# Moving a routed layer's expert products and gathers from a block of their own into the attention's written-out order

## The edit

The up, turn and down steps of layer 1's experts and the gathers become steps of the attention's list at given beats (counted from the start of layer 1, not from the last image): the five turns at beats 45 to 47, all eight ups at 48, one down in each of 49 to 56, one gather in each of 60 to 67. The turns, ups and downs take banks 0 and 1 from `a.pj`; the rings of `m1` go. `a.last` and the split of the list at the last maximum go, and with them the drain ahead of the block. Two waits are added: ACT's copy of the first turned slots waits for image 1's last scores, the first gather for all stores and for image 2's last scores. SP issues the stores in the order of the list, between the last sets of rows. The Silus stay on ACT behind the last value and ahead of the tail.

```diff
-         send=(22, 29, 31, 32, 35, 35, 36, 39), down=(23, 23, 25, 27, 27, 28, 31, 32),
+         send=(22, 29, 31, 32, 35, 35, 36, 39),
+         turn1=(45, 45, 46, 46, 47), up1=(48,) * 8, down=(49, 50, 51, 52, 53, 54, 55, 56),
+         fetch=(60, 61, 62, 63, 64, 65, 66, 67),
...
-            for e, beat in enumerate(c["down"]):
-                put((BATCH - 1) * beats + c["exps"] + beat - 20, "down", e)
+            for kind in ("turn1", "up1", "down", "fetch"):
+                for k, beat in enumerate(c.get(kind, ())):
+                    put(beat, kind, k)
...
-            a.steps, a.last, a.tail = steps[done:start], steps[start:rest], steps[rest:]
+            a.steps, a.tail = steps[done:rest], steps[rest:]
...
+                elif kind in ("turn1", "up1"):
+                    a.pj.plan_both((kind, w), "act")
+                elif kind == "down":
+                    for part in range(2):
+                        a.pj.plan_both((kind, w, part), "dve")
...
             # SP
-            maximum_rows(attns[1], range(TILES - 3, TILES))
-            for e in range(E1):
-                for c, (at, n) in enumerate(DN1):
-                    sp.wait_ge(*m1.dn.emptied((e, c)))
-                    row = e * CAPACITY + at
-                    sp.dma_start(y1_slots_d[row:row + n, :], ys1[0:n, e % 2, c, :]).then_inc(ys1_stored[e % 2], 16)
+            a1 = attns[1]
+            for kind, w in a1.steps:
+                if kind == "rows" and a1.shares * w[0] + w[1] >= TILES - 3:
+                    maximum_rows(a1, (a1.shares * w[0] + w[1],))
+                elif kind == "down":
+                    for c, (at, n) in enumerate(DN1):
+                        sp.wait_ge(*a1.pj.emptied(("down", w, c)))
+                        row = w * CAPACITY + at
+                        sp.dma_start(y1_slots_d[row:row + n, :], ys1[0:n, w % 2, c, :]).then_inc(ys1_stored[w % 2], 16)
...
             # PE
+            def slots_turned(a, g):
+                if g == 0:
+                    pe.wait_ge(xs1_loaded, 16)
+                key = ("turn1", g)
+                a.pj.wait_free(pe, key)
+                for u in range(2):
+                    for k in range(KD):
+                        mm = nc.tensor.transpose(a.pj.bank(key)[:, (2 * k + u) * P:(2 * k + u + 1) * P],
+                                                 xs1[:, 2 * g + u, k * P:(k + 1) * P], ident)
+                mm.then_inc(a.pj.full, 1)
+            def up_one(a, e):
+                if e == 0:
+                    pe.wait_ge(ld["f1"], 32)
+                key = ("up1", e)
+                a.pj.wait_free(pe, key)
+                pe.wait_ge(*a.pj.emptied(("turn1", ((e + 1) * CAPACITY - 1) // (2 * P))))
+                ...
-            for a, experts in ((attns[0], experts0), (attns[1], experts1)):
-                attention(a, a.steps)
-                for ring, keys in ((a.s, "s"), (a.st, "st"), (a.po, "po")):
-                    ring.wait_drained(pe, a.started[keys])
-                experts()
-            attention(attns[1], attns[1].last + attns[1].tail)
+            a0, a1 = attns
+            attention(a0, a0.steps)
+            for ring in (a0.s, a0.st, a0.po):
+                ring.wait_drained(pe)
+            experts0()
+            attention(a1, a1.steps + a1.tail)
...
             # ACT
+                    elif kind == "turn1":
+                        if w == 0:
+                            act.wait_ge(a.st.full, a.st.at[(1, a.units - 1, 2)] + 1)
+                        a.pj.wait_full(act, (kind, w))
+                        copy(xs1T[:, :, 2 * w * P:2 * (w + 1) * P],
+                             a.pj.bank((kind, w))[:, :].rearrange("p (k t) -> p k t", k=KD)).then_inc(a.pj.free["act"], 1)
+                    elif kind == "up1":
+                        a.pj.wait_full(act, (kind, w))
+                        nc.scalar.activation(gelT[:, w, :, :], a.pj.bank((kind, w))[:, 0:F1 // P * CAPACITY]
+                                             .rearrange("p (m t) -> p m t", t=CAPACITY), ACT.Gelu)\
+                            .then_inc(a.pj.free["act"], 1)
...
             # POOL
+                    elif kind == "fetch":
+                        if w == 0:
+                            for k in range(2):
+                                pool.wait_ge(ys1_stored[k], 16 * E1)
+                            pool.wait_ge(a.st.full, a.st.at[(2, a.units - 1, 2)] + 1)
+                        fetch(y1_slots_d, slot1_out[:, w:w + 1], y_back1[:, w, :], back1[w])
...
-            attention(attns[1], attns[1].steps + attns[1].last + attns[1].tail)
-            for k in range(2):
-                pool.wait_ge(ys1_stored[k], 16 * E1)
-            for i in range(TILES):
-                fetch(y1_slots_d, slot1_out[:, i:i + 1], y_back1[:, i, :], back1[i])
+            attention(attns[1], attns[1].steps + attns[1].tail)
```

More of the change, by code:

```diff
@@ L68 @@
          logits=(39, 40), choose=(43, 44, 44, 49, 49, 53, 53), ranks=(52, 52, 58, 62, 67, 68, 68, 71, 72),
-         send=(75, 75, 79, 80, 83, 83, 93, 96), down=()),
+         send=(75, 75, 79, 80, 83, 83, 93, 96)),
     dict(x=(0, 5, 10, 13), settle=(),
@@ L579, in program @@
         m1 = Stage()
-        m1.xt = Ring(banks[2:4], sem("m1_xt_full"), act=sem("m1_xt_free"))
-        m1.up = Ring(banks[4:6], sem("m1_up_full"), act=sem("m1_up_free"))
-        m1.dn = Ring(banks[2:4], sem("m1_dn_full"), dve=sem("m1_dn_free"))
         m1.g, m1.x = sem("m1_g"), sem("m1_x")
         DN1 = ((0, P), (P, CAPACITY - P))
-        for g in range(SLOT_TILES1 // 2):
-            m1.xt.plan_both(g, "act")
-        for e in range(E1):
-            m1.up.plan_both(e, "act")
-            for c in range(2):
-                m1.dn.plan_both((e, c), "dve")
         block = ctx.enter_context(nc.Block())
@@ L881, in ranks, with down @@
                 mm.then_inc(a.pj.full, 1)
-            def down(e):
+            def slots_turned(a, g):
[14 more added lines that the diff above has]
+                pe.wait_ge(*a.pj.emptied(("turn1", ((e + 1) * CAPACITY - 1) // (2 * P))))
+                for m in range(F1 // P):
+                    for k in range(KD):
+                        mm = nc.tensor.matmul(a.pj.bank(key)[:, m * CAPACITY:(m + 1) * CAPACITY],
+                                              f1a[:, e, k, m * P:(m + 1) * P],
+                                              xs1T[:, k, e * CAPACITY:(e + 1) * CAPACITY],
+                                              start=(k == 0), stop=(k == KD - 1))
+                mm.then_inc(a.pj.full, 1)
+            def down(a, e):
+                pe.wait_ge(*a.pj.emptied(("up1", e)))
                 for c, (at, n) in enumerate(DN1):
-                    m1.dn.wait_free(pe, (e, c))
+                    key = ("down", e, c)
+                    a.pj.wait_free(pe, key)
                     for f in range(2):
-                        mm = nc.tensor.matmul(m1.dn.bank((e, c))[0:n, 0:D], gelT[:, e, f, at:at + n],
+                        mm = nc.tensor.matmul(a.pj.bank(key)[0:n, 0:D], gelT[:, e, f, at:at + n],
                                               f1b[:, e, f, :], start=(f == 0), stop=(f == 1))
-                        if f == 1:
-                            mm.then_inc(m1.dn.full, 1)
+                    mm.then_inc(a.pj.full, 1)
             def attention(a, steps):
@@ L906, in attention @@
                         rows(a, *w)
+                    elif kind == "turn1":
+                        slots_turned(a, w)
+                    elif kind == "up1":
+                        up_one(a, w)
                     elif kind == "down":
-                        down(w)
+                        down(a, w)
                     elif kind == "value":
@@ L988, in experts0 @@
                     ring.wait_drained(pe)
[L990 to L1016, removed]
-            pe.wait_ge(ld["ident"], 16)
-            for a, experts in ((attns[0], experts0), (attns[1], experts1)):
-                attention(a, a.steps)
-                for ring, keys in ((a.s, "s"), (a.st, "st"), (a.po, "po")):
-                    ring.wait_drained(pe, a.started[keys])
-                experts()
-            attention(attns[1], attns[1].last + attns[1].tail)
+            pe.wait_ge(ld["ident"], 16)
+            a0, a1 = attns
[4 more added lines that the diff above has]
+            attention(a1, a1.steps + a1.tail)
         @block.scalar
@@ L1132, in _ @@
             attention(attns[1], attns[1].steps)
[L1133 to L1144, removed]
             for i in range(TILES):
@@ L1641, in settle, with rows_out @@
                     link(nc.vector.scalar_tensor_tensor(out=lam_rows, in0=odd, scalar=lam, in1=even, op0=ALU.mult, op1=ALU.add))
-            def rows_out(e):
+            def rows_out(a, e):
                 for c, (at, n) in enumerate(DN1):
-                    m1.dn.wait_full(dve, (e, c))
+                    key = ("down", e, c)
+                    a.pj.wait_full(dve, key)
                     if e >= 2:
```

(6 more changed lines are left out.)

3 lines of the change are left out of this document (2 added, 1 removed).

## The program it belongs to

```
x = L0_attn_x
xn = layernorm(x)
s = L0_attn(xn); g = silu(L0_ffn(xn)); x = x + s * g
xn = layernorm(x)
s = L1_attn(xn)              # 16 heads of 16, causal, rotary
g = silu(L1_ffn(xn)); return x + s * g

def L1_ffn(tokens):          # 1024 tokens, 8 experts, top 1, capacity 160
    probs = softmax(tokens @ gate.T); expert = argmax
    rank  = position of the token among those of its expert; kept if rank < 160
    hmid  = gelu(slots[e] @ w1[e])             # 160 x 256 by 256 x 256
    out_e = hmid @ w2[e]
    return probs[expert] * out_e[rank]         # 0 for a token not kept
```

## Where the time went without the edit

| | us |
|---|---|
| median of 3 runs (lowest, highest) | 560.18 (558.44, 562.69) |
| the profiled execution's time | 561.81 |
| its span, first to last instruction | 560.0 |
| PE busy | 469.0 (84%) |
| DVE busy | 357.3 (64%) |
| ACT busy | 244.0 (44%) |
| POOL busy | 201.3 (36%) |
| mean granted clock of TensorE | 0.927 |

### Its profile

How to read it: one execution, slowest core, us unless ns; L and a number is a source line. 1 busy time by engine, 2 the same in 40 slices (tenths; PEclk the granted TensorE clock), 3 DMA queues, 4 the chain that set the end, 5 groups by cost and what they waited for, 6 DMA issues and landing times.

```text
span 560.0 us, 11368 instructions
## 1 busy us (share of the span) xinstructions
PE 469.0 (84%) x4080; PEld 323.8 (58%) x4080; DVE 357.3 (64%) x887; ACT 244.0 (44%) x459; POOL 201.3 (36%) x276
## 2 busy tenths in 40 slices
PE   3377799889999997799999997877888888789961
PEld 1264576556566663477776775465665656567640
DVE  3878738998988774245422348878877777741435
ACT  1043545366386655633343322234153544654312
POOL 2441310353677424013000067227345574520324
PEclk9769979998999999999999999977679898999995
DMA  8850006404420100423332262007000013000204
GB/s 273 265 183 1 2 3 235 141 18 111 126 76 4 42 2 3 133 67 104 105 104 76 66 195 78 2 0 298 4 2 11 18 43 106 3 3 2 72 23 150
DMA packets 28831, 44.11 MB, mean 79 GB/s; under 512 B 5729, under 2 KB 25057, under 8 KB 27489
## 3 DMA queue, kind: packets, MB, share of 16 engines
q1 hardware_dynamic: 26473, 37.09, 20.7%
q0 software_dynamic: 2304, 6.29, 3.5%
HBM read 28.13 MB, written 14.94 MB: 77 GB/s over the span
## 4 chain that ended last, share of the span: by engine, by line
PE 60%; DVE 24%; issue 5%; POOL 4%; ACT 4%; DMA 2%; POOLq 0%; SPq 0%; DVEq 0%; ACTq 0%
PE bank L943 9%; PE bank L965 6%; PE bank L749 6%; PE bank L838 5%; PE bank L737 5%; DVE work L1441 5%; PE bank L845 4%; PE bank L773 4%; PE bank L866 3%; PE bank L769 3%; PE bank L888 3%; PE bank L797 2%; ACT work L1030 2%; PE bank L794 2%; PE bank L950 2%
## 5 line engine op out<-in xcount | busy, mean ns | idle before, releaser
L1030 ACT ACTIVATE work<-bank 96x1024 bf16<-96x1024 bf16 (+5 forms) x187 | 107.6, 587 | 114.7 <-PE bank L749 47.8
L1441 DVE TENSOR_REDUCE work<-bank 128x4 f32<-128x512 f32 (+1 forms) x144 | 96.7, 686 | 41.4 <-PE bank L773 39.1
L1072 ACT ACTIVATE work<-bank 128x512 f32<-128x512 f32 x144 | 83.8, 597 | 72.0 <-PE bank L797 41.4
L749 PE MATMUL bank<-identb,work 128*96 128x128 bf16 x576 | 51.5, 245 | 21.1 <-DVE work L1369 8.7
L1198 POOL COPY work<-work 128x1024 bf16<-128x1024 bf16 (+1 forms) x16 | 19.5, 1218 | 116.4 <-DVE work L1425 116.4
L749 PEld LDWEIGHTS bank<-identb,work 128*96 128x96 bf16 x576 | 45.8, 144 | 25.7 <-issue 18.2
L737 PE MATMUL bank<-wqkv,xnT 128*128 128x512 f32 (+1 forms) x128 | 53.3, 548 | 3.6 <-ACT xnT L1030 1.5
L769 PE MATMUL bank<-neg_ts,identb 128*128 128x512 bf16 (+1 forms) x144 | 47.1, 327 | 7.9 <-DVE work L1441 6.3
L1748 DVE TENSOR_TENSOR work<-work,bank 128x176 f32<-128x176 f32 x47 | 15.8, 336 | 59.4 <-ACT work L1125 59.1
L965 PE MATMUL bank<-moe,work 88*128 (+1 forms) x188 | 50.7, 395 | 0.0
L845 PE MATMUL bank<-work,cst 128*32 128x256 f32 (+1 forms) x768 | 50.0, 330 | 0.0
(11 more groups left out here) (204 smaller groups left out, 846.1 us busy)
## 6 DMA issues: line engine op xcount, KB each, us to landing
moe<-w_in SPq DMA_DIRECT2D x9, 1056.0 KB, 6.7
x_slots<-wo SPq DMA_DIRECT2D x41, 128.0 KB, 1.9
work<-x_slots SPq DMA_DIRECT2D x31, 128.0 KB, 2.2
y_slots<-work SPq DMA_DIRECT2D x31, 128.0 KB, 1.7
moe<-f1a_in SPq DMA_DIRECT2D x1, 2048.0 KB, 8.8
moe<-f1b_in SPq DMA_DIRECT2D x1, 2048.0 KB, 13.3
moe<-x_slots SPq DMA_DIRECT2D x1, 1280.0 KB, 6.0
work<-x_in SPq DMA_DIRECT2D x4, 256.0 KB, 5.8
```

What stands on the lines that cost most here:

```text
L749: mm = nc.tensor.transpose(bfv(a.pj.bank(key))[0:STACK, u, :], stack[:, 8 * g + u].rearrange("p s d -> p (s d)"), identb[:, :])
L1030: return nc.scalar.activation(dst, src, ACT.Copy)
L1072: nc.scalar.activation(pT[at % 6], a.st.bank(w)[:, :], ACT.Exp, scale=SCALE)\
L1441: nc.vector.tensor_reduce(here[:, first:first + len(ms), half], a.s.bank((b, q))[:, :].rearrange("p (m s) -> p m s", s=n), AX_X, ALU.max, ...
```

## Forecast, written ahead of the run

TensorE bounds the beats and last batch, then a chain with the gathers bounds the end. 6.4 us saved at the end less 4.1 lost in the last batch gives -2.3, so 557.9 us from 560.18, range 551.5 to 562.5.

## Measured

The kernel now needs 0.6% less time.

| | before | changed |
|---|---|---|
| median of 20 runs each, us | 562.5 | 558.6 |
| ratio, with its 95% interval | | 0.994 (0.9915 to 0.9971) |
| profiled execution: time, span | 561.81, 560.0 | 556.27, 554.5 |
| PE, DVE, ACT, POOL busy | 469.0, 357.3, 244.0, 201.3 | 462.5, 357.1, 243.3, 201.6 |

The change makes the kernel 0.6% faster, 3.2 us, where 0.4% (2.3 us) had been forecast: less than the 1% that was to count as a change, though its interval leaves 1 out. The ratio is taken over the fast runs alone, so it is not the quotient of the two medians, which lie 3.9 apart. The forecast of 557.9 was counted from a median of three runs (560.18), so it is its difference to the kernel before that can be compared, and not the 558.6.

What follows compares the result with a forecast made beforehand.

Steps and rivals of the forecast that it cites:

- Step 1, TensorE's work moves ahead: Beats 45 to 56: 27.5 us of moved work, 2.0 of holes filled, 0.6 of new waits; last down ends at 522.6.
- C: Start of exponential scores before the first slot turn; as rival, all 3.5 us of holes filled, 555.0 us, chance 0.13.
- Step 1, the rows at no cost: Stores in SP's queue around the last two sets of rows: TensorE uses rows four beats later, so no delay.
- T: The end of the last down product, forecast at 522.6 us.
- Step 2, POOL bounds the last batch: Last batch: gathers and cuts alternate on POOL's in-order queue; last values end at 543.7, 4.1 us later than before.
- The clock's term: Last values: 0.8 us added, between 0 and 1.5, for TensorE's lower granted clock after standing about 3.4 us.
- Step 3, the end: After the last values: no wait for gathers, DVE's own chain is next; 14.0 us against 20.4, 6.4 saved.
- The Trainium skill's rule on DVE starving POOL's DMAs: Gathers beside attention would cost more, as VectorE copies lock the descriptor port; forecast found little of it in the trace.
- A: Rival, last batch: POOL doesn't bound it, last values end at T + 15, 551.8 us on the median; chance 0.17.
- B: Rival, last batch: gathers on POOL dearer beside the attention, seven adding 0.55 us each, 561.8 us; chance 0.09.
- D: Rival, moved work in beats 45 to 56: no hole filled, 2.5 us of new waits, 561.8 us; chance 0.11.

Runs made afterwards that it cites:

- run 3: The changed kernel with all five turns of the slots at beat 45, ahead of the turned parts; ratio to the kernel before 0.9938.
- run 1: The changed kernel with all eight gathers moved behind the last product (beat 73); ratio to the kernel before 1.0025.
- run 2: The changed kernel with gathers at beats 60, 61, 63, four behind the last cut and one behind the last product; ratio to the kernel before 0.9915.
- run 5: The changed kernel with two downs at beats 59, 60 and gathers at 62, 64, 66, three at 68, two at 73; ratio to the kernel before 0.9867.
- run 6: The changed kernel with the last two downs at beats 59 and 60 and all gathers behind the last product; ratio to the kernel before 0.9952.
- Run 7: The changed kernel with the last two downs at beats 59 and 60 and all eight gathers ahead of the last cut; ratio to the kernel before 0.9970.
- run 4: The changed kernel with downs back at their old beats 59 to 68 and gathers behind the last product; ratio to the kernel before 0.9929.

## Looking back

### Why the prediction was right, point by point

- **Step 1, TensorE's work moves ahead: right in sum, by errors that cancel, and that is luck.** The last down ended at 48.1 for 47.6. The hole before the maxima's parts shrank from 1.50 to 0.36 and that before the second parts to nothing, as worked out. But the new waits in beats 45 to 48 were 2.5 us (2.2 for the parts' and turns' copies, 0.3 for the table load), where I had put 0.6 within 0 to 2.5. In return 3.1 us of the old holes were filled where I had put 2.0, and the moved work took about 27.2 for 27.5 (TensorE was busy for 45.3 us from C to the last down's end, and for 18.1 without that work in the kernel before). These are the waits of TensorE there in the kernel before, 3.5 in all, of which 0.4 is left:

```profile
PE bank L813 <- DVE work L1455: 2.2, 2, 1.5
PE bank L769 <- DVE work L1441: 0.5, 2, 0.4
PE bank L769 <- ACT moe L1030: 0.5, 1, 0.5
PE bank L749 <- ACT moe L1030: 0.3, 1, 0.3
```

  The reason that I gave, banks shared with ScalarE's copies, is what the waits name, and run 3 shows that the order of the turns doesn't matter to them.
- **Step 1, the rows at no cost: wrong.** "TensorE uses the rows four beats later, so nothing" took beats at the length that they had with downs among them. Without downs those four beats are 3 us, the rows' way takes longer, and TensorE stood for 2.11. SP's stores, of which that sentence spoke, were indeed no hindrance. The pause did not decide here, as POOL was later still, but it was the next bound: runs 1 and 2 came out 2 to 3 us slower than expected for it, and runs 5 and 6 show it by covering it.
- **Step 2, POOL bounds the last batch: right.** First gather at T + 5.1 (T + 5.5 forecast), 13.0 us from there to the last cut's end (13.3), last values 20.9 behind T (21.1). Run 7 shows that POOL does it alone. TensorE waited for a cut ahead of the last value only, and not ahead of the last two as forecast. The clock's term was put at 0.8 between 0 and 1.5 and measured 1.3: the last values ran from 537.47 to 540.26, 2.8 us for 1.5.
- **Step 3, the end: right.** 14.2 for 14.0, though DVE's first tile took 1.7 us for 0.9 beside POOL's product.
- **The Trainium skill's rule on DVE starving POOL's DMAs** played no part: the eight gathers took 944 to 1029 ns in the midst of the attention, against 946 to 1073 almost alone. It wasn't put to much of a test, as DVE was busy for only 1.23 of the 13.0 us in which seven of them ran.
- **Rivals.** A fell (the cuts did not wait for ScalarE), and its price was wrong as well: without POOL's gathers the last values ended at T + 18.1, not T + 15, so even at best A would have been some 3 us and not 6. B fell: 0.95 us a gather. D was right about the waits (2.5 us), and C nearly about the holes (3.1 of 3.5 filled); all of TensorE's waits up to the last down were 2.9 us, just below the 3 that was to speak for D.
- What the forecast did not see, since it took the change as a whole: the downs' move is what bares both bounds, and the move of turns and ups alone gives as much as all of it (run 4).

### What to carry to other kernels

A piece of work that fills its engine is also the cover of everything slow that runs beside it: before moving it, list what its stretch was hiding (here a chain of small DMAs and an in-order queue of cuts) and give each a time without it. When two bounds lie side by side, taking away either shows little, so test them together as well as alone, and leave as much of the filler behind as the longest hidden chain is long. Spread slow issues on an in-order queue over the places where it has time (before, behind and after what others wait for), rather than one per step: three, three and two gathers cost 0.9 us at the last values, eight in a row 7.

### What was not expected of the hardware

A pause of 2.4 us of TensorE (run 1, 529.9 to 532.4) was enough for the granted clock to be 0.55 in the stretch from 534 to 537, while the pause of 2.1 in the changed kernel (525 to 527) left it at 1.00 from 530 to 533. Run 3, with a pause of 2.0, stayed at 1.00 as well; runs 2 and 7, with pauses of 2.3 and 2.4, fell to 0.51 and 0.65 in windows of 3 and 2.3 us behind them. The pause in the earlier trace rows was longer, over 3 us. What a short pause costs was thus 0 or 1.6 us in kernels that differ in their gathers alone.

DVE's first multiplication and addition of the end took 0.86 and 0.83 us beside POOL's product, and 0.43 and 0.42 alone; in run 2 the multiplication took 1.87. POOL's product took 1.59 in the changed kernel, 1.41 in run 2, and 1.41 in the kernel before, where no such operation ran beside it. Both engines' operations read two buffers in SBUF. The Trainium skill, "SBUF — State Buffer" (Who interferes with whom), says that a DVE instruction with two SBUF inputs contends with a GpSimd instruction that reads SBUF; these rows agree. It costs the changed kernel 0.8 us of its end. A kernel that delays that multiplication by the length of the product wasn't tried.
